# GpSimd's tap products in four pieces, its rotated sums and key normalisations in two

### What is the reference?

```python
x = x + autocorrelation_attention(layernorm(x), ctx)      # top delays by FFT correlation
x = x + two_local_attention_layers(layernorm(x))          # DEPTH = 2, 8 heads of 64
x = x + gated_cross_attention(layernorm(x), ctx)
x = x + ternary_ffn_with_depthwise_conv(x)                # hidden 512, 3 taps

# one layer of the second block
q, k, v = split(shift_token(x) @ wqkv)
q, k = l2norm(q) * qs, l2norm(k) * ksc
q, k = q * cos * scale + rotate_half(q) * sin * scale, k * cos / scale + rotate_half(k) * sin / scale
o = softmax(mask(8 * q @ k.T)) @ v                        # windows of 64, one back
x = x + o @ wo
x = x + gated_gelu_ffn(layernorm(shift_token(x)))

# last block: the weight is rounded to -1, 0, 1, then a 3-tap convolution over tokens
h = depthwise_conv(act_quant(x) @ weight_quant(w1).T, conv_w)
```

### What was edited?

Each of the three long GpSimd operations is issued as several instructions on slices of the columns, one straight after the other, and the last one signals. The rotated sum and the keys' normalisation become two instructions of 256 columns, a tap product four of 128. The arithmetic, the order of the steps, and the steps that VectorE has are as before. In this kernel that is three sums, two key normalisations and three tap products on GpSimd.

```diff
             def rotated_sum(l, b, part):
                 pool.wait_ge(*banks.taken("qk"[part], l, b))
-                pool.tensor_tensor(t_cos[:, b, part, :], t_cos[:, b, part, :], t_sin[:, b, part, :], ALU.add).then_inc(
-                    pool_sum_ready.sem, 1)
+                for x in range(2):
+                    piece = slice(256 * x, 256 * x + 256)
+                    last = pool.tensor_tensor(t_cos[:, b, part, piece], t_cos[:, b, part, piece], t_sin[:, b, part, piece], ALU.add)
+                last.then_inc(pool_sum_ready.sem, 1)
 
             def normalised_keys(l, b):
                 pool.wait_ge(*rnorm_ready.after(l, b, 1))
                 pool.wait_ge(*summed_by(l, b, 1))
-                pool.tensor_tensor(per_head(kn[:, b, :]), per_head(t_cos[:, b, 1, :]),
-                                   rnorm[:, b, HEADS:].unsqueeze(2).to_broadcast([128, HEADS, DH]),
-                                   ALU.mult).then_inc(pool_kn_ready.sem, 1)
+                for x in range(2):
+                    piece, heads = slice(256 * x, 256 * x + 256), slice(HEADS + HALF * x, HEADS + HALF * x + HALF)
+                    last = pool.tensor_tensor(per_head(kn[:, b, piece]), per_head(t_cos[:, b, 1, piece]),
+                                              rnorm[:, b, heads].unsqueeze(2).to_broadcast([128, HALF, DH]), ALU.mult)
+                last.then_inc(pool_kn_ready.sem, 1)
...
             def tap_weights(k):
                 pool.wait_ge(ternary_ready, 1)
                 pool.wait_ge(taps_loaded, 16)
-                pool.tensor_tensor(tap_w[:, k, :], q1[:, :], tap_w[:, k, :], ALU.mult).then_inc(taps_ready, 1)
+                for x in range(4):
+                    piece = slice(128 * x, 128 * x + 128)
+                    last = pool.tensor_tensor(tap_w[:, k, piece], q1[:, piece], tap_w[:, k, piece], ALU.mult)
+                last.then_inc(taps_ready, 1)
```

### What did one profiled run look like?

One profiled execution on the slowest core, in us unless ns is written; L12 is line 12 of the kernel. 1 busy time (PEld: TensorE's weight loads), 2 busy tenths in 40 slices (PEclk: granted clock), 3 DMA queues, 4 the chain that ended last, 5 costly groups with the idle time before them and its releaser, 6 DMA issues.

```text
span 105.7 us, 2015 instructions; the slowest of 8 cores (105.0 to 105.7 us)
## 1 busy us (share of the span) xinstructions
PE 95.8 (91%) x624; PEld 67.6 (64%) x624; DVE 80.0 (76%) x272; ACT 60.0 (57%) x171; POOL 38.2 (36%) x55
## 2 busy tenths in 40 slices
PE   6999999899999999889999998599579989999980
PEld 2386467545774687677636576499468868766740
DVE  3326877699999596899979979997857756887481
ACT  0520120577669997856565999395376674353440
POOL 5320000328988807020298839504822200220000
PEclk9999999999999999999999999999999999999999
DMA  2989999994000000000000000000000000000001
GB/s 57 139 229 316 338 259 298 311 342 188 0 0 0 9 0 0 0 0 0 0 6 0 0 3 3 0 0 6 0 0 1 0 0 9 0 0 0 0 3 50
DMA packets 2828, 6.78 MB, mean 64 GB/s; under 512 B 353, under 2 KB 1661, under 8 KB 2561
## 3 DMA queue, kind: packets, MB, share of 16 engines
q1 hardware_dynamic: 2076, 5.78, 18.4%
q10 hardware_dynamic: 741, 0.87, 3.3%
HBM read 6.52 MB, written 0.13 MB: 63 GB/s over the span
## 4 chain that ended last, share of the span: by engine, by line
PE 45%; DVE 29%; ACT 17%; issue 5%; POOL 1%; DVEq 0%; ACTq 0%
ACT prob L1208 10%; PE bank L1762 5%; PE bank L1353 4%; PE bank L1354 4%; DVE ssq L891 3%; PE bank L1568 3%; DVE t_cos L904 3%; DVE t_sin L905 2%; PE bank L1559 2%; DVE xn L967 2%; PE bank L1497 2%; PE bank L1537 2%; DVE gel L974 2%; PE bank L1611 2%; PE bank L1602 1%
## 5 line engine op out<-in xcount | busy, mean ns | idle before, releaser
L672 POOL TENSOR_TENSOR rstd<-vareps,minus_half 128x1 f32<-128x1 f32 x10 | 5.9, 589 | 38.5 <-DVE vareps L738 29.4
L678 POOL TENSOR_TENSOR rnorm<-ssqc,minus_half 128x8 f32<-128x8 f32 x8 | 13.9, 1739 | 9.4 <-DVE ssqc L893 9.2
L1208 ACT ACTIVATE prob<-bank,nmax,rnorm 128x128 f32<-128x128 f32 x32 | 14.2, 463 | 1.7 <-DVE nmax L934 1.7
L1353 PE MATMUL bank<-zeros 128*128 128x512 bf16 x20 | 9.1, 455 | 1.0 <-DVE zeros L1142 1.0
L1578 PE MATMUL bank<-vx,probT 128*128 128x128 f32 x64 | 8.6, 282 | 1.1 <-DVE probT L1006 1.1
L1354 PE MATMUL bank<-zeros 128*128 128x512 bf16 x20 | 9.1, 455 | 0.0
L1578 PEld LDWEIGHTS bank<-vx,probT 128*128 128x128 f32 x64 | 7.7, 191 | 1.7 <-issue 1.3
L1497 PE MATMUL bank<-wqk_weights,yT 128*128 128x512 f32 x16 | 8.2, 606 | 0.3 <-ACT yT L1178 0.3
L1568 PE MATMUL bank<-head_wvo,yT 128*128 128x512 f32 x16 | 8.3, 599 | 0.0
L1602 PE MATMUL bank<-hT,w_weights 128*128 128x128 f32 (+1 forms) x48 | 6.4, 280 | 0.5 <-ACT hT L1223 0.5
L696 POOL TENSOR_TENSOR prob<-prob,rinv 128x256 f32<-128x256 f32 x8 | 4.8, 611 | 5.6 <-DVE rinv L942 5.6
(11 more groups left out here) (281 smaller groups left out, 237.4 us busy)
## 6 DMA issues: line engine op xcount, KB each, us to landing
wqk_weights<-weights_in SPq DMA_DIRECT2D x1, 1536.0 KB, 18.0
wvT_weights<-weights_in SPq DMA_DIRECT2D x1, 1024.0 KB, 11.5
tap_w<-rows_in SPq DMA_DIRECT2D x1, 768.0 KB, 12.3
w_weights<-weights_in SPq DMA_DIRECT2D x1, 682.0 KB, 15.0
wqk_weights<-weights_in SPq DMA_DIRECT2D x1, 512.0 KB, 9.3
q<-weights_in SPq DMA_DIRECT2D x2, 256.0 KB, 11.6
cst<-constants_in ACTq DMA_DIRECT2D x1, 320.0 KB, 8.5
cst<-constants_in ACTq DMA_DIRECT2D x1, 256.5 KB, 6.9
```

Source lines behind the costliest of these rows:

```text
L678: pool.tensor_tensor(rnorm[:, b, heads], ssqc[:, b, heads, 0], minus_half[:, :], ALU.pow).then_inc(rnorm_ready.sem, 1)
L1208: last = act.activation(prob[:, b, s, h, :], banks.of("sim", l, b, s)[:, h * 128:h * 128 + 128], ACT.Exp, bias=nmax[:, b, n:n + 1], scale= ...
L1353: pe.matmul(u[:, :], zeros[:, :], zeros[:, :].unsqueeze(1).to_broadcast([128, 4, 128]), start=True, stop=True).then_inc(*banks.fills("warm ...
```

### How long did it take before?

| what | value |
|---|---|
| time, median of 3 runs | 107.64 us (107.58 to 107.99) |
| the profiled execution | 107.45 us, span 105.7 us on its slowest core |
| busy: TensorE / VectorE / ScalarE / GpSimd | 95.8 / 80.0 / 60.0 / 38.2 us |
| chain that ended last | PE 45%, DVE 29%, ACT 17%, issue 5%, POOL 1% |
| GpSimd tap product, 128x512, x3 | 1265/1266/1267 ns (min/median/max) |
| GpSimd rotated sum, 128x512, x3 | 1267/1272/1275 ns |
| GpSimd key normalisation, 128x512, x2 | 1042/1042/1043 ns |
| VectorE nmax (L934), 128x4, x7 | 162/164/1252 ns |
| VectorE xn (L967), 128x64, x4 | 302/305/1400 ns |

### Faster or slower?

Run time went down by 1.2%.

The changed kernel takes 106.63 us, median of 4 runs (106.39 to 106.81); the kernel before takes 107.62 us (107.58 to 107.99). The ratio is 0.9882, 95% interval 0.9839 to 0.9925: 0.99 us faster. Beside the experiments the kernel before ran again and took 108.11 us there (median of 19 runs; 107.84 of 7 beside the last one, the moved tap product); the ratios there are to those runs, and leave out executions in a slower state into which any of these kernels can fall.

A forecast was written before the change was run, and what follows sets the result against it. Around the tap products layer 1's attention was taken to bound the kernel, VectorE being held up by GpSimd products. Terms -0.75 - 0.3 + 0.25 + 0.1 = -0.7 us, from 107.64 to 106.95 us, range 106.3 to 107.6.

The forecast's parts named there:

- the prediction's way to a slower kernel: VectorE doesn't get between back-to-back pieces, each stall grows to 1.7 us; 108.7 us; slower by over 0.5% given 0.08.
- First term, nmax: Layer 1 attention: nmax waits some 0.42 us instead of 1.25, so it and the exponentials end 0.75 us earlier.
- The price of four pieces: Tap product: 128 columns took 0.45 us, so four pieces take about 1.7 us where one product took 1.27.
- Second term, xn: At 73.7 us xn ends some 0.7 us earlier; rstd behind longer tap products leaves only about 0.3 kept.
- Cost term: Sums and keys grow 0.15 to 0.2 us each: about 0.25 lost before layer 1's nmax, 0.1 in layer 0.
- the stall of ssqc: Layer 1 keys: ssqc (0.58 us instead of 0.17) coming earlier doesn't help, as nmax waits for rnorm.

### Why was the prediction right, and where its sum was off?

**The main cause.** The kernel became 0.99 us faster because two short VectorE instructions on the path no longer stand still for a whole GpSimd tap product. They are nmax, which prepares a softmax's maxima, and xn, the half of a layer norm that reads SBUF: 1.25 and 1.40 us before, 0.44 and 0.59 after. With the tap products alone in four pieces, the time from the first clamped sum of squares in the attention block (ssqc) to the last product fell by 1.30 us of 79.93; with the rotated sums and key normalisations alone in two it rose by 0.30. Together that is -1.0 us. The forecast was 106.95 us and 106.63 were measured: the three terms of its sum missed by 0.07, 0.18 and 0.04 us, all to the same side, so none of the three hid another.

**The mechanism held.** The prediction said that VectorE gets in at the border of two GpSimd instructions. nmax (0.16 us by itself) took 1.25 us beside a whole product of 1.27, 0.44 beside pieces of 0.42, and 0.31 beside pieces of 0.28: it waits for the instruction under way, and ends with it. It was not slowed in proportion to the traffic, and pieces issued back to back do let it in, which the prediction's way to a slower kernel denied. The Trainium skill (SBUF — State Buffer, Who interferes with whom) says that a VectorE instruction with two inputs in SBUF, or in a two-port mode, and a GpSimd instruction that reads SBUF exclude each other for a whole instruction, and that reductions don't take part. These traces agree: nmax has its two inputs in SBUF and was held, and a reduction of 512 columns beside a GpSimd product kept its 0.69 us. xn and ssqc have a single tensor input in SBUF and were held too; in which mode they ran the traces don't show. Before the change xn is even recorded as started 0.08 us ahead of the product (73.65 and 73.73 us) and was held all the same.

**First term, nmax: 0.75 us expected, 0.82 measured.** Slightly undersized: the prediction's own 1.25 and 0.42 give 0.83. The stall fell by 0.81 us, and all of it reached the exponentials. The price of four pieces, 1.7 us, was right although the 0.45 us a piece that it came from add up to 1.8: back to back, one starts about 0.42 us after the other.

**Second term, xn: 0.3 us expected, 0.48 measured.** This is the step that missed by most. The prediction had the layer norm's xn end 0.7 us earlier and most of that lost, as the next power on GpSimd (rstd) stands behind two longer products. The queue was there: rstd's input was ready at 75.89 us and it started at 76.73, as the eighth piece ended. But xn's stall fell by 0.81 us, and the second xn started 3.90 us after the first tap piece, 4.38 before. With the third tap product moved away from in front of rstd the time from the one xn to the next fell by another 0.32 us, to 3.92, and 0.80 of the 0.81 us were kept. So the kind of loss was right, and its size was 0.32 instead of 0.4.

**Cost term: 0.35 us expected, 0.31 measured**, in layer 0 0.09 of it (0.1 expected) and in layer 1 0.22 (0.25 expected). The size was nearly right, the route in layer 1 was not. The prediction lengthened the second keys' product and pushed the inverse norms behind it. In the trace that product starts 0.52 us later than before: 0.21 because this execution began later, 0.09 from layer 0, 0.22 from layer 1. The inverse norms (rnorm) start 1.14 us after it as before, though it is 0.14 us longer: before the change they came 0.08 us after the held ssqc (58.79 to 59.37 us), which is now ready at 59.49, while the product runs to 60.01. So the stall of ssqc that went away, of which the prediction expected no help, hid the longer product. The 0.22 us arose earlier: the sum and the first keys' product ended later, and the second piece of the latter held the ssqc before it for 0.45 us instead of 0.17, which moved VectorE's rotations and the sum that the second keys' product needs. Pieces shorten a stall, but the longer total can also reach an instruction that was free before.

**What was not on the list.** Nothing in the prediction said how short a piece is too short. With eight pieces of 64 columns the stall of nmax was the shortest, and the kernel took 108.68 us, ratio 1.0066 (1.0025 to 1.0106) to the kernel before: sixteen pieces ahead of rstd made TensorE wait 2.3 us, and on four of the eight cores of the traced execution its clock fell to 1.2 GHz afterwards, at 1.1 to 1.4 us each.

### What carries over to other kernels?

When a short VectorE instruction shows several times its usual duration and ends together with a GpSimd instruction, look whether it is on the path (the chain of work that ends last): if so, cut the GpSimd instruction, or move it to where VectorE has nothing of that kind. Cut only the ones that hold something up (here the taps; cutting sums and keys cost 0.3 us), and only so far that the longer total doesn't delay what queues behind it on GpSimd. Moving one product out of the queue in front of a waited-for result gave 0.3 us on top of the pieces.

### What did the runs show of the hardware?

- A GpSimd two-input product has a fixed price per instruction. Back to back, two of 512 columns took 2.49 us, eight of 128 took 3.35, sixteen of 64 took 4.49: 1.245, 0.419 and 0.281 us each, so about 2.15 ns a column and 0.14 us an instruction. The Trainium skill (GPSIMD Engine Reference, Elementwise — side-by-side cycle accounting) states about 2.6 cycles an element for two inputs; an estimate from its 1.2 GHz is 2.17 ns, and the slope here agrees.
- A TensorE wait of 2.3 us was followed by a fall to 1.2 GHz for about 3.4 us on four of eight cores that all had the same wait, while waits of 0.79 us (whole products) and 1.12 us (four pieces) in the same place left the clock at 2.4 GHz. Why it falls on some cores and not on others these runs don't show.
- The copy of probT out of PSUM runs beside the tap pieces at its full speed, while nmax right before it was held: its length doesn't decide whether a GpSimd product stops it. Reading SBUF alone doesn't either: vareps, one column read from SBUF, took its usual 0.15 us beside the pieces (75.74 us), where ssqc (8 columns) beside a keys' product and xn (64 columns) beside a tap product were held. These runs don't separate the column count from the operation's form.
